# GpSimd's gathers of x held back by the batches of the count, and four one-hot buffers for the count

**Profile.** One profiled execution on the slowest core, in us unless ns is written; L12 is line 12 of the kernel. 1 busy time (PEld: TensorE's weight loads), 2 busy tenths in 40 slices (PEclk: granted clock), 3 DMA queues, 4 the chain that ended last, 5 costly groups with the idle time before them and its releaser, 6 DMA issues. The chain is left out here.

```text
span 3418.8 us, 52858 instructions
## 1 busy us (share of the span) xinstructions
PE 2097.2 (61%) x12592; PEld 1812.6 (53%) x12592; DVE 2154.3 (63%) x5522; ACT 1534.9 (45%) x5149; POOL 1947.8 (57%) x2030
## 2 busy tenths in 40 slices
PE   2567726666666666666566626666666666666565
PEld 1455515556566555655444525556655555555544
DVE  6576527666666666666555626666666666666577
ACT  0015514444444444544555614444444444444554
POOL 4415555666666666666355564666666666666265
PEclk6568867776767777677677866776777767777655
DMA  5416655555555555555245554555555555555321
GB/s 125 80 74 262 274 159 143 152 154 157 154 153 153 154 155 151 156 154 152 71 188 200 218 161 141 148 153 155 152 155 155 154 157 156 153 153 151 111 56 31
DMA packets 386069, 511.26 MB, mean 150 GB/s; under 512 B 75321, under 2 KB 298235, under 8 KB 373268
## 3 DMA queue, kind: packets, MB, share of 16 engines
q0 software_dynamic: 101952, 326.75, 30.8%
q1 hardware_dynamic: 274712, 179.39, 17.9%
q10 hardware_dynamic: 9104, 1.86, 0.3%
HBM read 382.63 MB, written 142.96 MB: 154 GB/s over the span
## 5 line engine op out<-in xcount | busy, mean ns | idle before, releaser
L1242 POOL DMA_INDIRECT g_rows<-node_kv,edge_key_sb x1564 | 1478.4, 945 | 913.1 <-issue 415.8
L1412 ACT ACTIVATE acc<-g_ps_sum 128x127 f32 x1564 | 420.5, 269 | 691.9 <-issue 498.9
L1477 PE MATMUL g_ps_sum<-g_hot,g_rows 128*128 128x128 f32 x3128 | 597.1, 348 | 163.5 <-ACT acc L1416 118.0
L1496 PE MATMUL g_ps_q<-g_qw,g_hot_t 128*128 128x128 f32 x3128 | 629.6, 372 | 106.7 <-DVE g_rows L1268 43.5
L1416 ACT ACTIVATE acc<-acc,g_gained,g_scale x1564 | 601.1, 384 | 136.0 <-issue 120.5
L1477 PEld LDWEIGHTS g_ps_sum<-g_hot,g_rows 128*128 128x128 f32 x3128 | 545.1, 259 | 203.7 <-ACT acc L1416 138.2
L1496 PEld LDWEIGHTS g_ps_q<-g_qw,g_hot_t 128*128 128x128 f32 x3128 | 586.6, 282 | 119.5 <-issue 58.0
L1522 PE MATMUL g_ps_a<-g_ends,head_of_row 112*8 112x56 f32 x224 | 38.0, 270 | 551.9 <-DVE g_alpha L1303 461.9
L1485 PE MATMUL g_ps_hot<-ident,g_hot_t 128*128 128x128 f32 x1564 | 310.9, 325 | 50.6 <-issue 29.0
L1268 DVE TENSOR_TENSOR g_rows<-g_rows,g_ps_q 128x512 f32<-128x512 f32 (+1 forms) x446 | 263.3, 608 | 118.2 <-remote 85.2
L1522 PEld LDWEIGHTS g_ps_a<-g_ends,head_of_row 112*8 112x8 f32 x224 | 13.5, 88 | 576.1 <-issue 576.1
(11 more groups left out here) (247 smaller groups left out, 3204.1 us busy)
## 6 DMA issues: line engine op xcount, KB each, us to landing
g_qw<-node_q SPq DMA_DIRECT2D x1564, 64.0 KB
g_rank_row<-edge_rank SPq DMA_DIRECT2D x110, 448.0 KB
g_rows<-node_kv,edge_key_sb POOLq DMA_INDIRECT x1564
node_agg<-n_agg SPq DMA_DIRECT2D x24, 256.0 KB, 2.3
node_rows<-node_x SPq DMA_DIRECT2D x2, 1792.0 KB
node_q<-l_blank_q SPq DMA_DIRECT2D x1, 3200.0 KB
node_q<-n_q_sb,node_slot POOLq DMA_INDIRECT x112
node_kv<-n_kv,node_id POOLq DMA_INDIRECT x112
```

Of the source, the lines that this page charges most:

```text
L1242: g_.indirect_dma_start(out=rows[b % U][:, g, :], out_offset=None, in_=scratch["kv"][:, :], in_offset=bass.IndirectOffsetOnAxis(ap=tab["ke ...
L1412: a.activation(acc[:, bass.ds(w + 1, P - 1)], ps_sum[q % 2][:, n, 1:P], ACT.Copy).then_inc(s["copied"], 1)
L1477: ins = t.matmul(ps_sum[q % 2][:, n, :], rows[b % U][:, g, D:2 * D], hot[b % U][:, g, :], start=True, stop=True)
L1496: ins = t.matmul(ps_q[q % 2][:, n, :], hot_t[b % 2][:, g, :], qw[b % 2][:, g, :], start=True, stop=True)
```

**Timings so far.**

| what | value |
|---|---|
| time, median of 3 runs | 2810.78 us (2806.79 to 2811.38) |
| span of the profiled execution | 3418.8 us |
| VectorE, TensorE, GpSimd, ScalarE busy | 63%, 61%, 57%, 45% of the span |
| first one-hot of the count begins, last matmul of it ends | 74.7 us, 207.3 us |
| gathers of x: first begins, last begins | 51.7 us, 131.0 us |
| last VectorE operation of `edge_tables` begins | 224.6 us |

**Computes.**

```python
src, dst = edge_index[0], edge_index[1]        # dst is sorted
emb = relu(layernorm(x))
for l in range(2):
    k, q, v = typed_linear(emb, ntype, Wk[l]), ..., ...
    a = (rel_apply(k[src], etype, Watt[l]) * q[dst]).sum(-1) * pri[l][:, etype].T / SQRT_D
    ex = exp(a - segment_max(a, dst)[dst])
    alpha = ex / (segment_sum(ex, dst)[dst] + 1e-16)
    agg = segment_sum(alpha[..., None] * rel_apply(v[src], etype, Wmsg[l]), dst)
    out = silu(typed_linear(agg, ntype, Wa[l]))
    ...                                        # gate with emb, layer norm
return x + emb @ Wff + bff
```

**Patch.** The one-hot buffers are four in place of two, and VectorE's wait for the count is set by their number. The loops of VectorE and TensorE go over 14 rounds of four batches in place of 28 rounds of two. GpSimd issues the first ten gathers as before; gather i, from the tenth on, waits until i - 9 batches are counted.

```diff
-        hot_lo = [sb(f"e_hot_lo{u}", [P, P, G], BF16) for u in range(2)]
-        hot_hi = [sb(f"e_hot_hi{u}", [P, NT, G], BF16) for u in range(2)]
+        HOTS = 4
+        ROUNDS = B // HOTS
+        AHEAD = 10
+        hot_lo = [sb(f"e_hot_lo{u}", [P, P, G], BF16) for u in range(HOTS)]
+        hot_hi = [sb(f"e_hot_hi{u}", [P, NT, G], BF16) for u in range(HOTS)]
...
                 def hots(b, u, i):
                     if i is not None:
-                        dve.wait_ge(s["counted"], b - 1)
+                        dve.wait_ge(s["counted"], b - HOTS + 1)
...
-                hots(0, 0, None)
-                hots(1, 1, None)
-                with dve.Fori(1, HALF) as i:
-                    hots(i * 2, 0, i)
-                    hots(i * 2 + 1, 1, i)
+                for u in range(HOTS):
+                    hots(u, u, None)
+                with dve.Fori(1, ROUNDS) as i:
+                    for u in range(HOTS):
+                        hots(i * HOTS + u, u, i)
...
-                with pe.Fori(0, HALF) as i:
-                    count(i * 2, 0)
-                    count(i * 2 + 1, 1)
+                with pe.Fori(0, ROUNDS) as i:
+                    for u in range(HOTS):
+                        count(i * HOTS + u, u)
...
                 for i in range(TT):
+                    if i >= AHEAD:
+                        pool.wait_ge(s["counted"], i - AHEAD + 1)
                     g.indirect_dma_start(out=tab["x"][:, i, :], ...)
```

More of the change, by code:

```diff
@@ L490, in edge_tables @@
         x_in = [s[f"x_in{n}"] for n in range(LOADS)]
-        HALF = B // 2
         tiles_of = lambda a: a.rearrange("p (q k) -> p k q", k=K7)
```

**Predicted.** The prediction took VectorE, stopped by GpSimd's gathers, to bound the count; 18 us from spreading the gathers, plus small terms for buffers and preparation, made about 20 us, so 2791 us, from 2769 to 2808.

**Outcome.** Change in run time: -0.37%.

The changed kernel took 2800.39 us against 2810.53 us, a ratio of 0.9963 with a 95% interval from 0.9952 to 0.9974: 10.1 us faster, where about 20 us were forecast. One execution of the changed kernel, of 2850.85 us, is left out of that comparison as disturbed; the fastest took 2796.69 us.

A forecast was written before the change was run, and what follows sets the result against it.

The forecast's parts named there:

- What bounds the count: In the count of 56 batches: VectorE is the bound and gathers stop it, 37.6 us in all, about 0.92 us each.
- Spreading the gathers: In the count: 46 gathers spread one to each batch make it about 115 us in place of 132.6, 18 us gained.
- The buffers: Late in the count: four buffers remove VectorE's 0.28 us wait at every second batch, 0.1 us a batch at most.
- The path behind the count: After the count: gathers and the store of x stay off the path, so the gain of about 20 us arrives whole.
- The expected 1 us ahead of the count: In the preparation before 74.7 us: with fewer gathers there, VectorE loses perhaps 1 us less.
- The other side: In the count: a gather released mid-pair holds the next pair 1.3 us, 46 times; kernel 2825 us; chance of slower 0.07.

**Why the direction was right and the cause was wrong.**

The kernel got 10.1 us faster, where 20 us were forecast. The main cause is the buffers and not the gathers. With four one-hot buffers alone the kernel took 2799.5 us against 2809.4 us (ratio 0.9961, 0.9947 to 0.9975), as the whole change did (0.9963); with the wait of the gathers alone it took 2809.4 us (1.0005, 0.9995 to 1.0014). That the time of 2800.4 us lies between the 2769 and 2808 us forecast is luck: the term that made up 18 of the 20 us brought nothing, and a side term that the sum leaves about 1 us brought all of the gain.

**What bounds the count.** The prediction said that the gathers stop VectorE, 37.6 us in nine waits and 0.92 us for each gather. This step failed. It rests on a profiled execution with a span of 3418.8 us, 608 us above the timed runs. A second profile of the same kernel, with a span of 2810.6 us, has none of these waits: beside the gathers VectorE was busy 9.3 us of 10, and the count took 93.4 us, not 132.6. The nine waits belonged to that execution. They were one of 16 groups of waits with no named releaser, which ran through all its stages; 400.3 us of them stood before one scan of the edge stage. What disturbed it isn't known. That its waits in the count ended with the last gather was taken as proof that the gathers made them, and it was none: in the undisturbed execution gathers run beside the same loop and hold nothing. (The gathers were also counted unevenly, 41 beside the count for the price of one and then "eight more than before", which would be 46 less 38; in that trace 39 begin after 74.7 us. Nothing hangs on it, as the price was nothing.)

**Spreading the gathers, 18 us of the 20.** Measured: nothing. The gathers alone held back left VectorE's waits as they were (20 waits of 0.3 us at most, on TensorE). They need no spreading, because beside the count they already come one to each pair of one-hots. With the gathers free and four buffers they began 1.44 us apart, the pitch of the pairs; in the disturbed execution, with VectorE idle most of the time, they began mostly 1.30 us apart. Each took 1.13 us where it took 1.00 us beside an idle VectorE, and VectorE's operations kept their 1.09 and 0.52 us: GpSimd gives way, not VectorE. The Trainium skill says in "GPSIMD Engine Reference", section "8. Key points", that GpSimd shares its SBUF interfaces with VectorE and contends with instructions that have two SBUF inputs, as the one-hots do. The 0.13 us that a gather loses agree with it; a price for VectorE is not to be seen here.

**The buffers, "0.1 us a batch at most".** Here the mechanism was right, and it was the term that was mis-sized: it is 0.20 us a batch, and it is the whole gain. With two buffers the first one-hots of the batches stand 1.639 us apart (74.65 to 164.82 us, 55 steps), with four 1.436 us (74.29 to 153.25 us); 55 times 0.203 are 11.2 us. What sets the pitch with two buffers is the round of one buffer. In the second profile of before a pair of one-hots starts at 77.92 us and ends at 79.45; TensorE's matmuls on it start at 79.50, 14 for this pair and 14 for the next:

```profile
79.50 3.01 PE L640 MATMUL e_ps_h<-e_hot_hi,e_hot_lo 128*128 128x50 bf16 x28 [0.29 <-DVE e_hot_hi L574]
```

The pair that takes the same buffer again starts at 81.20: 3.28 us for two batches, where VectorE's own pace would be 2.87. Four buffers give the round 5.7 us, and VectorE never waits. Half as many turns of the loop with two buffers left the time at 1.0002 (0.9993 to 1.0012) and the wait at every second batch, so the loop is no part of it.

The size was missed in three ways. By its own numbers 0.28 us at every second batch are 0.14 us a batch and not 0.1 at most, and the sum leaves about 1 us for them, as if only the last ten batches had them; all 54 batches behind the first two did. Then the idle time of 0.28 us was read as the cost of the wait, but VectorE's instructions overlap when none of them waits: the next one-hot starts 0.09 us before the end of the one before (75.66 plus 0.52 against 76.09). A wait costs this overlap too, and two batches cost 0.41 us more, not 0.28. And the pair was put at 1.53 us, from the start of its first one-hot to the end of its second, where the pitch of pairs with no wait between them was 1.44 us in the very first two batches of the trace of before:

```profile
74.75 1.09 DVE L571 TENSOR_TENSOR e_hot_lo<-e_row_of,e_lo_t 128x1792 bf16<-128x1792 bf16 x1
75.75 0.52 DVE L574 TENSOR_TENSOR e_hot_hi<-e_row_of,e_hi_t 128x700 bf16<-128x700 bf16 x1
76.19 1.08 DVE L571 TENSOR_TENSOR e_hot_lo<-e_row_of,e_lo_t 128x1792 bf16<-128x1792 bf16 x1
```

The Trainium skill has the pattern in "Perfetto Trace Analysis", section "Optimization Strategy": "the same gap repeating for a stretch of the kernel on the engine that should be saturated" can mean too few buffers. The trace agrees: with two buffers 0.30 us at every second batch at the start of the count, with four none.

**The path behind the count.** This held. The stage ended 10.75 us earlier (184.97 against 174.22 us), the later stages took 2625.6 us before and 2624.8 us after, and the last gather began at 143.0 us, far ahead of the end. The count itself ended 11.6 us earlier (168.01 against 156.44 us). Behind it 0.8 us of that went again: 50 matmuls took 4.00 us at a mean granted clock of 0.63 in the second profile of before, and 4.85 us at 0.50 in the changed kernel. This doesn't follow the change, as with the wait of the gathers alone they took 4.85 us too. The expected 1 us ahead of the count did not come from the gathers: the count began at 74.3 us with and without their wait, given four buffers.

**The other side.** A gather that holds the next pair for 1.3 us, 46 times, would have made the kernel slower. With two buffers and a held gather at each batch this had every chance to show, and the time was 1.0005 of that before.

**What to carry to other kernels.**

Hold the span of a profile against the timed runs before reading a wait from it. Where it is a fifth longer, and waits with no named releaser stand in every stage, take a second profile or price nothing by those waits. With two buffers between two engines, add up one buffer's round (fill, use, both handovers; here 3.28 us against twice 1.44): if it is longer than two fills of the busier engine, that engine waits however evenly the two are matched. Take the loss from the pitch and not from the listed waits, which came to 3.8 us here where 11.2 us were lost. More buffers are worth the difference (four were tried here, three not). When a change has two parts, the plain part may carry the gain: here the throttle on the gathers can be left out.

**What the runs showed of the hardware.**

- VectorE's operations on bf16 tiles in SBUF and GpSimd's indirect DMAs ran side by side for some 60 us with no cost to VectorE: 1.09 us for each large one-hot with gathers beside it and without. The gather went from 1.00 to 1.13 us beside VectorE with four buffers, and to a median of 1.30 us in the second profile of before.
- Two engines that work on each other's buffers were by the profile both busy for 10.00 of 10 us (VectorE and TensorE, four buffers) against 9.29 and 9.36 us with two. TensorE's clock was granted at 0.50, its lower level of 1.2 GHz, in all of them, so none of the gain in the count is the clock's.
